# Block-diagonal attention in a fused AdaLN, attention and FFN kernel: score matmuls on 64x32 tiles, and second-attention outputs over 128 partitions

**Profiler page.** How to read it: one execution, slowest core, us unless ns; L and a number is a source line. 1 busy time by engine, 2 the same in 40 slices (tenths; PEclk the granted TensorE clock), 3 DMA queues, 4 the chain that set the end, 5 groups by cost and what they waited for, 6 DMA issues and landing times.

```text
span 716.1 us, 32290 instructions
## 1 busy us (share of the span) xinstructions
PE 660.8 (92%) x14176; PEld 602.7 (84%) x14176; DVE 471.8 (66%) x1074; ACT 331.4 (46%) x706; POOL 218.3 (30%) x196
## 2 busy tenths in 40 slices
PE   2455899999999999999999999999999999999997
PEld 2344788989999898989999898989989898988897
DVE  3465956667776766667776766667766766766552
ACT  3255435454445445454445445454445445353422
POOL 0120314324132334324132333324132333323122
PEclk9656789999999999999999999999999999999999
DMA  5143000010101010010101010010101010010100
GB/s 146 44 136 113 3 17 3 7 43 4 46 5 46 4 47 3 3 47 4 46 4 46 4 47 3 3 46 5 46 4 46 4 32 2 4 31 5 32 3 30
DMA packets 19709, 20.75 MB, mean 29 GB/s; under 512 B 3536, under 2 KB 18512, under 8 KB 19584
## 3 DMA queue, kind: packets, MB, share of 16 engines
q1 hardware_dynamic: 19584, 18.81, 8.9%
HBM read 14.61 MB, written 4.19 MB: 26 GB/s over the span
## 4 chain that ended last, share of the span: by engine, by line
PE 58%; DVE 7%; issue 4%; POOL 2%; ACT 1%; POOLq 0%; DVEq 0%; ACTq 0%
PE down_bank L566 11%; PE gate_bank L372 9%; PE up_bank L372 8%; PE x_bank L364 6%; PE b_banks L519 5%; PE a_banks L364 4%; PE a_banks L452 3%; PE a_banks L385 3%; PE b_banks L364 2%; POOL qk L964 2%; DVE nw_a L760 2%; PE b_banks L385 2%; PE gate_bank L552 1%; DVE nw_t L764 1%; PE a_banks L422 1%
## 5 line engine op out<-in xcount | busy, mean ns | idle before, releaser
L976 POOL TENSOR_TENSOR gl<-gu,gh 128x512 fp32r<-128x512 f32 x64 | 82.2, 1284 | 228.2 <-ACT gh L721 228.2
L566 PE MATMUL down_bank<-wdn_hi,gh 128*128 128x256 f32 x256 | 76.4, 298 | 0.7 <-POOL gl L976 0.7
L372 PE MATMUL gate_bank<-uh,win_hi 128*128 128x256 f32 x256 | 76.3, 298 | 0.2
L372 PE MATMUL up_bank<-uh,wup_hi 128*128 128x256 f32 x256 | 73.8, 288 | 0.0
L372 PE MATMUL up_bank<-ul,wup_hi 128*128 128x256 f32 x256 | 72.3, 283 | 0.0
L372 PE MATMUL up_bank<-uh,wup_lo 128*128 128x256 f32 x256 | 72.1, 281 | 0.0
L566 PE MATMUL down_bank<-wdn_lo,gh 128*128 128x256 f32 x256 | 71.9, 281 | 0.0
L566 PE MATMUL down_bank<-wdn_hi,gl 128*128 128x256 f32 x256 | 71.9, 281 | 0.0
L372 PE MATMUL gate_bank<-ul,win_hi 128*128 128x256 f32 x256 | 71.7, 280 | 0.0
L372 PE MATMUL gate_bank<-uh,win_lo 128*128 128x256 f32 x256 | 71.7, 280 | 0.0
L777 DVE TENSOR_REDUCE mxb<-b_banks 128x16 f32<-128x512 f32 x32 | 21.9, 686 | 56.7 <-PE b_banks L385 56.7
(11 more groups left out here) (152 smaller groups left out, 1927.3 us busy)
## 6 DMA issues: line engine op xcount, KB each, us to landing
xa<-in_x SPq DMA_DIRECT2D x16, 256.0 KB, 3.7
xres<-in_x SPq DMA_DIRECT2D x16, 256.0 KB, 3.9
out<-outb SPq DMA_DIRECT2D x16, 256.0 KB, 3.9
stage<-in_w_inT SPq DMA_DIRECT2D x2, 512.0 KB, 3.3
stage<-in_w_upT SPq DMA_DIRECT2D x2, 512.0 KB, 3.4
stage<-in_w_downT SPq DMA_DIRECT2D x2, 512.0 KB, 3.5
stage<-in_w_qkv SPq DMA_DIRECT2D x2, 384.0 KB, 3.9
we<-in_w_emb SPq DMA_DIRECT2D x1, 512.0 KB, 4.6
```

Source lines behind the costliest of these rows:

```text
L372: mm = pe.matmul(dst, w[a][:, k, c0:c0 + P], mov[b][:, k, :], start=(first and k == 0 and j == 0), stop=(last and k == KT - 1 and j == 2), ...
L566: mm = pe.matmul(Db[:, t * D:(t + 1) * D], stat[a], wdn[b][:, 2 * c + i, :], start=(c + t + i + j == 0), stop=(c == PAIRS - 1 and i == 1 a ...
L976: pool.tensor_tensor(gl[:, c % 2], gu[:, c % 2], gh[:, c % 2].bitcast(F32), ALU.subtract).then_inc(f_lo, 1)
```

**Old kernel.**

- time, median of 3 runs: 718.1 us (717.05 to 718.22)
- the profiled execution's own time: 717.9 us
- its span, first to last instruction: 716.1 us
- mean granted TensorE clock: 0.964 of full speed
- PE busy: 660.8 us, 92% of the span
- DVE, ACT, POOL busy: 471.8, 331.4, 218.3 us
- instructions on PE: 14176

**Reference program.**

```python
# first layer; the scale and shift of a sequence come from cond
xn = rms_norm(x, g_norm) * (1 + scale) + shift
q, k, v = heads(xn @ W_qkv)                       # 16 heads x 16
q, k = rms_norm(q, g_q), rms_norm(k, g_k)         # norm inside each head
o = softmax(q @ k.T * 16 ** -0.5) @ v             # 32 tokens see 32 tokens
r = o + o @ W_out

# second layer
h1 = rmsnorm(r, ln1_w)
attn = softmax(causal((h1 @ Wq.T) @ (h1 @ Wk.T).T / 4)) @ (h1 @ Wv.T) @ Wo.T
mod = 0.1 * tanh(attn @ A)
h = rmsnorm(r, ln2_w)
gate = silu(h @ W_in.T + (mod * (h @ A)) @ B)
out = x + r + (gate * (h @ W_up.T)) @ W_down.T
```

**Modification.**

**Scores.** A tile now has 64 rows and 32 columns: 64 partitions hold four heads, k is held four times, each copy with one head's features kept (`kmask` has four columns; the old two-column mask lives on as `omask`), and a matmul has 128 moving columns. `a_scores` and `b_scores` are one step each, of 32 matmuls. ACT has four steps `a_k_out0` to `a_k_out3`, and four `b_k_out`, in place of two each.

**Where they land.** `a_place` puts the two row tiles g into the two banks of `Ab`. `b_place` puts a score tile on the partitions of strip j = (2m + g + b) mod 4 and into bank b mod 2, so that strips of the second attention are head groups in place of sequences.

**v and the outputs.** For the output product the rows of `pTb` in strip j are then keys of one group of four heads. A new SP step `b_move` copies v from `vs2` to `vj` inside SBUF in 16 DMAs (32 partitions x 2 x 64 elements) so that each strip has its group's v. `b_pv` is one step of 32 matmuls on 128x32 tiles, which add four heads over the 128 partitions at once, and four such are added in PSUM.

**Around it.** `ORDER` and `WEIGHTS_AT` are new, and the buffers `we`, `wvn`, `won` of the weights' preparation now lie in `gu`, `outb[0]` and `th`. SP's program is written out without its loop. The core of the diff:

```diff
 ORDER = [
...
+    ("b_k_out0", 0), ("b_v0", 0), ("a_rms", 1), ("b_q_out", 0), ("f_gate2", -1), ("b_k_out2", 0), ("b_k_out3", 0),
...
-        kmask = sb("kmask", [P, 2])
+        kmask = sb("kmask", [P, 4])
+        omask = sb("omask", [P, 2])
...
-        we = sb("we", [P, KT, 2 * D])
-        wvn = sb("wvn", [P, KT, D])
-        won = sb("won", [P, KT, D])
...
+        vj = sb("vj", [P, TB, 4, 4 * R])
-        k1p, k2p = sb("k1p", [P, TB, KT, 4, 2, S]), sb("k2p", [P, KT, TB, 4, 2, S])
+        k1p, k2p = sb("k1p", [P, TB, KT, 4, 4, S]), sb("k2p", [P, KT, TB, 4, 4, S])
...
+                elif name == "b_move":
+                    wait(sp, done["b_v_out0"], n)
+                    wait(sp, done["b_v_out1"], n)
+                    wait(sp, done["b_pv"], n - 1)
+                    for b in range(4):
+                        for j in range(4):
+                            u = (j - b) % 4
+                            sp.dma_start(vj[32 * j:32 * j + 32, :, b, :],
+                                         vs2[32 * b:32 * b + 32, :, 4 * R * u:4 * R * u + 4 * R]).then_inc(v_moved, 16)
...
-            def scores(banks, strips, stat, mov, start):
+            def scores(place, stat, mov, start):
                 for t in range(TB):
                     for m in range(KT):
                         for b in range(4):
-                            for r in strips:
-                                rows = slice(32 * r, 32 * r + 32)
-                                c = (r % 2) * 256 + t * P + m * 64
-                                mm = pe.matmul(banks[32 * b:32 * b + 32, r // 2, c:c + 64],
-                                               stat(t, m)[rows, 32 * b:32 * b + 32], mov(t, m)[rows, 64 * b:64 * b + 64],
-                                               start=start, stop=True, skip_group_check=True)
+                            for g in range(2):
+                                rows = slice(64 * g, 64 * g + 64)
+                                mm = pe.matmul(place(t, m, b, g), stat(t, m)[rows, 32 * b:32 * b + 32],
+                                               mov(t, m)[rows, P * b:P * b + P], start=start, stop=True,
+                                               skip_group_check=True)
...
+            def b_place(t, m, b, g):
+                j = (2 * m + g + b) % 4
+                c = (b // 2) * 256 + t * P
+                return Bb[32 * j:32 * j + 32, b % 2, c:c + P]
...
-                    for h in range(8 * i, 8 * i + 8):
-                        j = 4 * (h % 8 // 2) + 2 * (h // 8) + h % 2
-                        for b in range(4):
-                            rows = slice(32 * b, 32 * b + 32)
-                            mm = pe.matmul(Bb[32 * b:32 * b + 32, 0, t * R:(t + 1) * R], pTb[rows, t, j, :],
-                                           vs2[rows, t, h * HD:(h + 1) * HD], start=(h == 0), stop=(h == H - 1),
-                                           skip_group_check=True)
+                    wait(pe, done["b_flip0"], n)
+                    wait(pe, done["b_flip1"], n)
+                    wait(pe, v_moved, n, 16 * 16)
+                    for t in range(TB):
+                        for h in range(4):
+                            for b in range(4):
+                                hz = 4 * (2 * (b % 2) + b // 2) + h
+                                mm = pe.matmul(Bb[32 * b:32 * b + 32, 0, t * R:(t + 1) * R], pTb[:, t, hz, :],
+                                               vj[:, t, b, h * R:(h + 1) * R], start=(h == 0), stop=(h == 3),
+                                               skip_group_check=True)
```

More of the change, by code:

```diff
@@ L35 @@
 ORDER = [
[4 rows of a table removed]
-    ("x_shift", 1), ("a_flip0", 0), ("f_up0", -1), ("m_tanh", -1), ("x_square", 2), ("f_hi3", -2), ("m_mul", -1),
-    ("a_pv0", 0), ("x_hi", 1), ("m_turn", -1), ("a_pv1", 0), ("x_lo", 1), ("m_out", -1), ("f_gate0", -1),
-    ("o_odd", 0), ("f_lo3", -2), ("o_even", 0), ("o_hi", 0), ("f_down3", -2), ("o_lo", 0), ("f_tanh0", -1),
-    ("f_half0", -1), ("r_mm", 0), ("f_mul0", -1), ("f_out", -2), ("f_gate1", -1), ("r_square", 0), ("r_load", 0),
-    ("f_store", -2), ("r_rms", 0), ("a_qk1", 1), ("f_tanh1", -1), ("a_copy1", 1), ("f_up1", -1), ("f_half1", -1),
-    ("r_norm0", 0), ("a_qk0", 1), ("r_norm1", 0), ("a_square1", 1), ("f_mul1", -1), ("a_sum1", 1), ("r_turn", 0),
-    ("r_add", 0), ("f_gate2", -1), ("r_hi", 0), ("a_square0", 1), ("r_lo", 0), ("a_sum0", 1), ("b_k", 0),
[7 rows of a table removed]
+    ("x_load", 2), ("m_mul", -1), ("a_pv0", 0), ("m_turn", -1), ("x_scale", 1), ("a_pv1", 0), ("m_out", -1),
+    ("x_shift", 1), ("f_gate0", -1), ("o_odd", 0), ("o_even", 0), ("x_hi", 1), ("f_down3", -2), ("x_lo", 1),
+    ("o_hi", 0), ("f_tanh0", -1), ("o_lo", 0), ("f_half0", -1), ("r_mm", 0), ("f_mul0", -1), ("f_out", -2),
+    ("a_qk0", 1), ("r_square", 0), ("r_load", 0), ("f_store", -2), ("a_qk1", 1), ("r_rms", 0), ("x_square", 2),
[14 rows of a table added]
 ]
@@ new lines, in do @@
+                elif name == "b_scores":
+                    wait(pe, done["b_q_out"], n)
+                    for h in range(4):
+                        wait(pe, done[f"b_k_out{h}"], n)
+                    if isinstance(n, int) and n == 0:
+                        pe.wait_ge(prep, 3)
+                    for bank in range(2):
+                        pe.matmul(Bb[:, bank, :], identb[:, :], maskb[:, :, :].rearrange("p h s -> p (h s)"),
+                                  start=True, stop=False, skip_group_check=True)
+                    scores(b_place, lambda t, m: q2T[:, m, t, :],
+                           lambda t, m: k2p[:, m, t].rearrange("p b h s -> p (b h s)"), False).then_inc(done[name], 1)
+                elif name == "b_pv":
+                    wait(pe, done["b_flip0"], n)
+                    wait(pe, done["b_flip1"], n)
+                    wait(pe, v_moved, n, 16 * 16)
+                    for t in range(TB):
+                        for h in range(4):
+                            for b in range(4):
[3 more added lines that the diff above has]
+                                               skip_group_check=True)
@@ L788, in softmax @@
                     wait(dve, done[f"{x}_weigh{t}"], n)
-                    wait(dve, done["a_pv1" if x == "a" else f"b_pv{2 * t + 1}"], n - 1)
+                    wait(dve, done["a_pv1" if x == "a" else "b_pv"], n - 1)
                     dve.transpose(pT[:, t].rearrange("p h s -> p (h s)"),
@@ L940, in _ @@
             dve.wait_ge(v2_loaded, 64)
-            for h in range(2):
-                own = heads[:, :].rearrange("p (a h) -> p h a", h=2)[:, h, :]
-                ins = dve.tensor_reduce(kmask[:, h:h + 1], own, AX_X, ALU.add)
+            for n_own, mask in ((2, omask), (4, kmask)):
+                own = heads[:, :].rearrange("p (a h) -> p h a", h=n_own)
+                ins = dve.tensor_reduce(mask[:, :], own, AX_X, ALU.add)
             ins.then_inc(prep, 1)
```

100 lines of the change are left out of this document (41 added, 59 removed), and 24 rows, old and new, of the table ORDER.

**Estimate beforehand.** PE alone was taken to bound the long middle, latency and weight splitting the start. Savings of 45.1 us in twelve middle intervals, 5.0 at the start and 6.5 at the end made 56.6, giving 661 us, range 650 to 690 (forecast's own 652 to 672).

**Effect.** Faster: a run takes 5.8% less time than it did.

The changed kernel takes 676.5 us, the median of 4 runs (674.3 to 677.75), against 718.1 before: the ratio is 0.942, with a 95% interval of 0.9393 to 0.9448. The prediction was 661 with a range of 650 to 690, so the sign and the range held and the point was 15 us too low; the forecast's own range, 652 to 672, was missed.

A forecast was written before the change was run, and what follows sets the result against it.

The forecast's parts named there:

- three savings: On PE, per block: 1.26 us from scores, 2.55 from the heads' sum, 0.35 from no longer waiting for POOL's scaling.
- The charge of 0.4: Per block in us, for PE waits at the residual's turn, whose cover of 4.5 us just fits, and similar places.
- The move of v: Sixteen SP DMAs a block, all landed 10.2 us after `b_v_out1`, covered by 11.5: costed at nothing, at most 0.8 us.
- v comes late: Rival: slower SP issues delay v at `b_pv`, each 0.1 us more per issue adding 1.5 us; chance 0.07 while still faster.
- its case at 0.6: Late-v rival with 0.6 us per issue and a 4.6 us landing: v 2.1 us late a block, 692 us in all.
- half rate: Rival: `b_scores` row tiles sharing a bank take turns, 2.3 us instead of 1.35: 674, or 688 with first attention; chance 0.12.
- the queues: Rival: DVE's in-order queue, with ACT and POOL in each softmax, loses 1.5 us a block: 682 us; chance 0.13.
- The start: First 115 us, to block 3: half of three blocks' savings, 5.6, less 0.6 for uncovered k copies: 5.0 us gained.
- The end: The 99 us after block 15's `x_scale`: two heads' sums and three score steps save 7.0 us, of which 6.5 taken.
- Full-height tiles: Rival: `b_pv`'s 128x32 tiles don't overlap, so it takes 5.8 us and the kernel gets slower, 735 us; chance 0.03.
- the signs named: Expected: about 9056 PE instructions, `x_scale` 36.6 us apart, PE over 97% busy, `b_pv` 0.85 us without DMA wait, issues near 0.5.

The follow-up runs named there:

- twelve moves: Changed kernel with the four moves of v that stay on their own partitions made by ACT copies, SP issuing the other twelve: 660.1 us, ratio 0.9212.
- the kernels without that wait: Changed kernel with four of sixteen moves of v made as ACT copies, 660.1 us; or with one DMA for all sixteen, v landing in wrong places, 661.1 us.
- The new order alone: Kernel before with its own scores, sum and copies and no move of v, but in the changed kernel's order of steps: 783.1 us, ratio 1.0866.
- the two runs of the scores alone: Kernel before with only 64x32 score tiles, four k copies and one score step, at the first or second half's old place: 727.9 and 730.9 us.
- the second run of the scores alone: Kernel before with only the new scores, each joined step where the second half of the split one stood: 730.9 us, ratio 1.0186.

**Why the prediction was right and where it missed.**

**PE's work in the middle: right.** With the moves out of the way (twelve moves) the period falls by 40.36 - 36.24 = 4.12 us. The prediction's three savings add to 1.26 + 2.55 + 0.35 = 4.16. The scores' part was measured by itself (1.44 with waits of the passes); what remains, 2.68, is the sum and POOL's wait, forecast as 2.90; the sum has its price from the rows (0.88 in place of four times 0.88) and no run of its own. The charge of 0.4 for steps that "fit with nothing over" was not due: behind the turn of the residual, at `b_k`, PE waited 0.9 us in five waits of the middle (2.3 in six of the whole execution), and at the turn itself it waited for nobody there. In the changed kernel 0.5 us a block came from the late v instead, so the period of 36.75 met the 36.6 by two errors of opposite sign. The 660 and 661 of the kernels without that wait meet the 661 in the same lucky way: with twelve moves the middle gave 49.4 us for 45.1 and the start 1.2 for 5.0.

**The move of v: the step that failed.** It was costed at nothing, on 0.51 us an issue and 10.2 us to the last landing against a cover of 11.5. An issue takes 0.64 to 0.79 in a row of sixteen, and v is there after 12 to 13 us. The cover was wrong too where it counted most: the 12.5 us between `b_v1` and `b_pv` are the middle's, and in the last block they are 9.7. The rival "v comes late", with a chance of 0.07, is what happened; its case at 0.6 took too short an issue and too late a landing (4.6 us, measured 1.8), 13.6 us in all, and so 692. By its own working its gain is gone from 0.71 a transfer on, not 0.75; at the measured landing an issue of 0.7 left most of it. The delay cost 16.4 us by the medians of the changed kernel and of the one with twelve moves, 15 by their ratios to before, half of it in the end. That the range of 650 to 690 holds 676.5 is luck: it was widened past 672 for *half rate* and *the queues*, and neither came.

**The start: 5.0 forecast, 0.9 measured.** Half of the three blocks' savings was counted there. The interval from block 2 to block 3 did shrink, from 41.7 to 36.4 us, which is more than the 5.0; the two before it grew by 1.0 and 3.4. The new order alone brings 1.2 and 2.3, the second with an issue gap of its own in it. The prediction weighed the order only by the waits it removes in the middle. The rows of the start point to first attention: ahead of its output product PE waits 10.1 us for DVE's transposes (L472 in the waits above), where before had

```profile
PE a_banks L452 <- DVE pTa L790: 3.8, 1, 3.8
```

Whether the order, or the splitting of weights at its new places, makes these late is open.

**The end: 6.5 forecast, -0.8 measured, 7.5 with twelve moves.** The term was right within 1 us, and the moves took it: 4.6 us of waits and the lower clock behind them. The forecast had at most 0.8 a block for a wait at `b_pv`, the middle's cover for the end, and no clock.

**The rivals.** *Half rate* is refuted: `b_scores` with both row tiles in one bank (1.18) and `a_scores` with two banks (1.16) cost the same. The rule of the Trainium skill's TensorEngine Tiling (Array Packing), "Gotcha 1: PSUM Pressure", cited in the prediction, does not show in these rows. *Full-height tiles* overlap: 64 instructions in 0.73 us, not 5.8. *The queues bind* does not hold in the new order (0.6 us of waits a block in the middle, and 0.4 of that for v); in the old one, as the two runs of the scores alone show, the scores' saving turned into waits for ACT and POOL. Of the signs named, the instruction count, the period, PE's share and the sum's price came true; "no wait at `b_pv`" and "issues near 0.5" did not, and pointed to the cause.

**What to carry to other kernels.**

Price a row of small transfers by the measured issue time of such a row, times the count, plus one landing; a single issue from the kernel's preamble is too cheap a row, and here half the size cost the same. Take the cover from the block that has the least of it, not from the middle. A wait on the bounding engine costs more than its length where the engine's clock is lower behind it. In a kernel pipelined by hand, a saving and the order that can use it belong together: here the order alone lost 9% (by the gap among its 256 small instructions), the scores alone 1 to 2%, and together with the joined sum they gained 6%, or 8% with four of the moves done as copies.

**What the runs showed of the hardware.**

- A DMA of 32 partitions inside SBUF costs SP 0.64 to 0.79 us when sixteen of 16 KB are issued in a row, and 0.64 to 0.70 in rows of 32 of 8 KB; four in a row cost ACT 0.64 to 1.09 us each. One DMA of 128 partitions and 256 KB took SP 0.61.
- In runs of 192 to 256 small instructions PE stood for up to 2.4 us with nothing to wait for that the profile shows; with twelve long matmuls in between, 10.7 us of such gaps became 0.7. Long runs are not the whole of it: in the second run of the scores alone there is a gap behind 98 small instructions that follow twelve long matmuls, and fourteen such gaps, 7.2 us, in all. What fills the gap no row tells. The Trainium skill, Runtime: NRT & Kernel Launch, "Instruction fetch mechanics", says that the fetch of instructions is hidden behind the rate at which they are dispatched; no run here shows whether this is a place where it is not.
- After waits of 2.16, 2.61 and 2.46 us in the end of the changed kernel the granted clock was at its lower level for the next step and the matmuls behind it, some 3 us each time; after the same wait of 2.61 us in the kernel of twelve moves it stayed at 1.00. In the changed kernel the wait of 2.61 us came 14 us after the one of 2.16; in the other none came shortly before it. What tells the two apart is open.
